# Quantisation and the first feed-forward as one stage: loads with semaphores of their own, tokens turned first, weights in halves, GpSimd's clears moved, two turn banks

### What does this kernel compute?

```python
def absmean_quant(w):
    scale = jnp.mean(jnp.abs(w))
    mask = (jnp.abs(w) >= scale * 0.7).astype(w.dtype)
    return jnp.sign(w) * mask
def _L0_ffn_ref(x, w1, b1, w2, b2):              # w1 1024 x 256, w2 256 x 1024
    h = jnp.einsum('bsd,fd->bsf', x, absmean_quant(w1)) + b1
    h = jax.nn.gelu(h, approximate=False)
    return jnp.einsum('bsf,df->bsd', h, absmean_quant(w2)) + b2
x = x + 0.5 * _L0_ffn_ref(_layernorm(x), ...)    # first stage
x = x + _L0_attn_ref(_layernorm(x), ...)         # 16 heads, causal
x = x + 0.5 * _L0_ffn_ref(_layernorm(x), ...)    # same weights again
...                                              # experts, retention, experts
```

### Which lines change?

The stage `quantize_phase` is gone and its work is part of the first feed-forward's block. The loads of x, of w1 with the identity, of w2 and of the biases have semaphores of their own. VectorE first normalises and splits the first group, TensorE turns it and ScalarE copies it out of PSUM; then VectorE makes each threshold and quantises each weight in two halves, and ScalarE copies the turned w1 while VectorE copies the turned w2 and halves it. TensorE turns w2 after up chunk 1. GpSimd halves the bias, and clears `Kp` after it has added the bias to group 1, and `V` after group 2. The turned tokens use PSUM banks 6 and 7 in turn, not bank 6 alone, in both feed-forwards. Buffers `w1n`, `w2n` and `absw` lie over buffers that attention uses later.

The diff, cut: the removed stage stands above, and the new `sync` issues the same loads in the same order with the semaphores named.

```diff
@@ -97,10 +97,15 @@
     def __init__(self, whole):
         self.flat, self.at = whole[:].rearrange("p e c -> p (e c)"), 0
         self.V = self.place([NT, NH, HP], F32, "p (t h d) -> p t h d", t=NT, h=NH)
+        at = self.at
         self.O = self.place([NT, D], F32, "p (t d) -> p t d", t=NT)
+        self.at = at
+        self.w1n = self.place([NF, D], F32, "p (n d) -> p n d", n=NF)
+        self.w2n = self.place([KD, F0], F32, "p (k f) -> p k f", k=KD)
 
         self.Qp = self.place([STEP_BUFFERS, HG, S], BF16, "p (r h t) -> p r h t", r=STEP_BUFFERS, h=HG)
         self.Kp = self.place([STEP_BUFFERS, HG, S], BF16, "p (r h t) -> p r h t", r=STEP_BUFFERS, h=HG)
+        self.absw = self.flat[:, self.at:self.at + 2 * NF * D].bitcast(F32)
         self.E = self.place([2, HG, 4 * P], F32, "p (n h t) -> p n h t", n=2, h=HG)
         self.wn = self.place([4, KD, D], F32, "p (n k d) -> p n k d", n=4, k=KD)
 
...
+class Quantize:
...
+        self.w_here = [sig("q_w1_loaded"), sig("q_w2_loaded")]
+        self.quant, self.ready2 = sig("q_quantized"), sig("q_w2_ready")
+        self.pe_done, self.act_done = sig("q_sums_then_turns_done"), sig("q_row_sums_then_w1_ready")
+
+    SUMS = (4, 5)
+
+    def turned_bank(self, n):
+
+        return self.m.ps[:, 2 + n, :].bitcast(F16)
+
...
+        sp.dma_start(m.x[:, GT:, :], h[:, GT:, :]).then_inc(self.x_here.sem, 16)
+        for n, w in enumerate((a["L0_attn_Wq"], a["L0_attn_Wk"], a["L0_attn_Wv"], a["L0_attn_Wo"])):
+            sp.dma_start(m.over.wn[:, n], w.rearrange("(c p) d -> p c d", p=P)).then_inc(self.later.sem, 16)
...
+    def gpsimd_bias(self, pool, link):
+        pool.wait_ge(self.bias_here.sem, 32)
+        link(self.nc.gpsimd.tensor_scalar(self.m.b2h[:], self.m.b2h[:], 0.5, None, ALU.mult))
+
+    def gpsimd_clear(self, link, n):
+
+        V, Kp = self.m.over.V, self.m.over.Kp
+        if n == 0:
+            link(self.nc.gpsimd.memset(Kp[QK:QK + PARTS], 1.0))
+        else:
+            link(self.nc.gpsimd.memset(V[:, :, :, HD:HP], 0.0))
+            link(self.nc.gpsimd.memset(V[:, :, :, HD:HD + 1], 1.0))
+
+    def scalar_sums(self, act):
+        for n, w in enumerate((self.w1n, self.w2n)):
+            act.wait_ge(self.w_here[n].sem, 32 - 16 * n)
+            if n == 1:
+                act.wait_ge(self.act_done.sem, 1)
+            self.nc.scalar.activation(self.absw, w.rearrange("p c d -> p (c d)"), ACT.Abs,
+                                      accum_out=self.rows[:, n:n + 1]).then_inc(self.act_done.sem, 1)
+
+    def scalar_w1(self, act):
+        for n in range(2):
+            act.wait_ge(self.pe_done.sem, 3 + n)
+            self.nc.scalar.copy(self.m.w1qT[:, :, n * F0 // 2:(n + 1) * F0 // 2],
+                                self.turned_bank(n).rearrange("p (k f) -> p k f", k=KD)).then_inc(self.act_done.sem, 1)
+
+    def tensor_total(self, pe, n):
+        pe.wait_ge(self.act_done.sem, n + 1)
+        pe.matmul(self.m.ps[:, self.SUMS[n], 0:1], self.m.ones[:], self.rows[:, n:n + 1], start=True,
+                  stop=True).then_inc(self.pe_done.sem, 1)
+
+    def tensor_w1(self, pe):
+        for n in range(2):
+            pe.wait_ge(self.quant.sem, n + 1)
+            for k in range(KD):
+                for j in range(NF // 2):
+                    at = (k * NF // 2 + j) * P
+                    last = pe.transpose(self.turned_bank(n)[:, at:at + P], self.q1[:, n * NF // 2 + j, k * P:(k + 1) * P], self.m.ident16[:])
+            last.then_inc(self.pe_done.sem, 1)
+
+    def tensor_w2(self, pe):
+        for n in range(KD):
+            pe.wait_ge(self.quant.sem, 3 + n)
+            pe.wait_ge(self.act_done.sem, 3 + n)
+            for j in range(NF):
+                last = pe.transpose(self.turned_bank(n)[:, j * P:(j + 1) * P], self.q2[:, n, j * P:(j + 1) * P], self.m.ident16[:])
+            last.then_inc(self.pe_done.sem, 1)
+
+    def vector_first(self, dve, link):
+        link(self.nc.vector.memset(self.m.ones[:], 1.0))
+        dve.wait_ge(self.x_here.sem, 16)
+
+    def vector_ident(self, dve):
+        dve.wait_ge(self.w_here[0].sem, 32)
+        self.nc.vector.tensor_copy(self.m.ident16[:], self.m.ident[:])
+
+    def vector_threshold(self, dve, link, n):
+        t = self.thr[:, n, :]
+        dve.wait_ge(self.pe_done.sem, n + 1)
+        link(self.nc.vector.tensor_scalar(t[:, 0:1], self.m.ps[:, self.SUMS[n], 0:1], 1.0 / (F0 * D), 0.7, ALU.mult, ALU.mult))
+        link(self.nc.vector.tensor_scalar(t[:, 1:2], t[:, 0:1], -1.0, None, ALU.mult))
+
+    def vector_quantize(self, dve, link, n):
+        for half in range(2):
+            if n == 0:
+                w, q = (t[:, half * NF // 2:(half + 1) * NF // 2, :].rearrange("p c d -> p (c d)") for t in (self.w1n, self.q1))
+            else:
+                w, q = self.w2n[:, half, :], self.q2[:, half, :]
+            if n + half > 0:
+                dve.wait_ge(self.quant.sem, 2 * n + half)
+            link(self.nc.vector.tensor_scalar(self.below[:], w, self.thr[:, n, 1:2], None, ALU.is_le))
+            self.nc.vector.scalar_tensor_tensor(out=q, in0=w, scalar=self.thr[:, n, 0:1], in1=self.below[:],
+                                                op0=ALU.is_ge, op1=ALU.subtract).then_inc(self.quant.sem, 1)
+
+    def vector_w2(self, dve):
+        for n in range(KD):
+            dve.wait_ge(self.pe_done.sem, 5 + n)
+            self.nc.vector.tensor_scalar(self.m.w2qT[:, :, n * P:(n + 1) * P], self.turned_bank(n).rearrange("p (f q) -> p f q", f=NF),
+                                         0.5, None, ALU.mult).then_inc(self.ready2.sem, 1)
+
...
+def ffn_phase(nc, m, a, sig, experts=False, begun=False, quantize=False):
...
         y = sb("ffn_y", [P, GT, D], F32)
@@ -348,6 +358,8 @@
                 nc.gpsimd.tensor_tensor(xg, xg, m.b2h[:, None, :].broadcast_to([P, GT, D]), ALU.add).then_inc(biased.sem, 1)
             if not begun:
                 root(0)
+            if quantize:
+                q.gpsimd_bias(pool, link)
             bias(0)
             for n in range(steps):
                 g, f = divmod(n, NF)
@@ -355,6 +367,9 @@
                     root(g + 1)
                 if g + 1 < NG and f == 4:
                     bias(g + 1)
+                if quantize and g < 2 and f == 5:
+                    pool.wait_ge(biased.sem, biased.at(g + 2))
+                    q.gpsimd_clear(link, g)
                 if experts:
 
                     pool.wait_ge(hi.sem, hi.at(n + 1))
@@ -363,6 +378,8 @@
 
         @block.sync
         def _(sp):
+            if quantize:
+                q.sync(sp)
             if experts:
                 for n in range(steps):
                     if n >= RAW:
@@ -382,9 +399,9 @@
             def transposes(g):
                 for part in range(2):
                     pe.wait_ge(split.sem, split.at(2 * g + part + 1))
-                    if 2 * g + part > 0:
-                        pe.wait_ge(tcopied.sem, tcopied.at(2 * g + part))
-                    bank = ps[:, TB, :].bitcast(F16)
+                    if g > 0:
+                        pe.wait_ge(tcopied.sem, tcopied.at(2 * g + part - 1))
+                    bank = ps[:, TB + part, :].bitcast(F16)
                     for k in range(KD):
                         for i in range(GT):
                             j = k * GT + i
@@ -395,6 +412,8 @@
                 g, f = divmod(n, NF)
                 if f == 0:
                     pe.wait_ge(tcopied.sem, tcopied.at(2 * g + 2))
+                if quantize and n in (0, NF // 2):
+                    pe.wait_ge(q.act_done.sem, 3 + 2 * n // NF)
                 if n >= 2:
                     pe.wait_ge(gelu.sem, gelu.at(n - 1))
                 for k in range(KD):
@@ -406,6 +425,8 @@
             def down_chunk(n):
                 g, f = divmod(n, NF)
                 pe.wait_ge(lo.sem, lo.at(n + 1))
+                if quantize and n == 0:
+                    pe.wait_ge(q.ready2.sem, KD)
                 if f == 0 and g >= 2:
                     pe.wait_ge(added.sem, added.at(g - 1))
                 for i in range(GT):
@@ -416,10 +437,18 @@
                                          stop=(f == NF - 1 and part == 1), skip_group_check=True)
                 last.then_inc(down.sem, 1)
 
+            if quantize:
+                pe.wait_ge(chain.sem, chain.at(1))
+                q.tensor_total(pe, 0)
             transposes(0)
+            if quantize:
+                q.tensor_total(pe, 1)
+                q.tensor_w1(pe)
             for n in range(steps + 2):
                 if n < steps:
                     up_chunk(n)
+                    if quantize and n == 1:
+                        q.tensor_w2(pe)
                     if n % NF == 6 and n // NF + 1 < NG:
                         transposes(n // NF + 1)
                 if n >= 2:
@@ -432,6 +461,14 @@
 
         @block.scalar
         def _(act):
+            if quantize:
+                q.scalar_sums(act)
+                for part in range(2):
```

(71 more changed lines are left out.)

### Where does the old version spend its time?

One profiled execution on the slowest core, in us unless ns is written; L12 is line 12 of the kernel. 1 busy time (PEld: TensorE's weight loads), 2 busy tenths in 40 slices (PEclk: granted clock), 3 DMA queues, 4 the chain that ended last, 5 costly groups with the idle time before them and its releaser, 6 DMA issues. The chain is left out here.

```text
span 1579.7 us, 32733 instructions
## 1 busy us (share of the span) xinstructions
PE 1201.6 (76%) x11892; PEld 831.8 (53%) x11892; DVE 1161.8 (74%) x2338; ACT 671.2 (42%) x1532; POOL 566.8 (36%) x759
## 2 busy tenths in 40 slices
PE   2786659999998765538999993888888328999991
PEld 1453424444443533327988881444444228888881
DVE  7656766777772578777888774999899576788774
ACT  1452115666667365525555551111111124565550
POOL 6313410000000266413444442565657412544440
PEclk9997889999999887859999996999999658999996
DMA  4001840343300144312111113101110011111115
GB/s 148 1 1 40 132 109 10 52 56 47 42 2 1 58 134 137 104 54 65 47 40 45 41 41 117 41 27 37 31 34 14 16 59 47 44 43 43 43 41 170
DMA packets 63555, 87.58 MB, mean 55 GB/s; under 512 B 10658, under 2 KB 43490, under 8 KB 63330
## 3 DMA queue, kind: packets, MB, share of 16 engines
q1 hardware_dynamic: 53794, 63.77, 16.2%
q0 software_dynamic: 7488, 20.46, 4.1%
q10 hardware_dynamic: 2176, 2.10, 0.4%
HBM read 63.29 MB, written 22.81 MB: 55 GB/s over the span
## 5 line engine op out<-in xcount | busy, mean ns | idle before, releaser
L1432 ACT ACTIVATE ex_gelu<-ps,ex_biases 128x128 f32<-128x128 f32 x624 | 178.4, 369 | 202.5 <-PE ps L1389 202.5
L838 DVE TENSOR_REDUCE at_max_pieces<-ps 128x1 f32<-128x512 f32 (+3 forms) x384 | 189.9, 550 | 65.6 <-PE ps L686 50.3
L1389 PE MATMUL ps<-ex_gelu_parts,ex_weights 128*128 128x128 f16 x3744 | 223.2, 220 | 0.0
L820 ACT ACTIVATE expert_weights<-ps 128x512 f32<-128x512 f32 (+3 forms) x384 | 173.1, 491 | 114.1 <-PE ps L699 75.6
L1389 PEld LDWEIGHTS ps<-ex_gelu_parts,ex_weights 128*128 128x128 f16 x3744 | 213.5, 98 | 0.0
L1467 DVE COPY ex_weights<-expert_weights 128x2048 f16 (+1 forms) x234 | 199.8, 881 | 0.7 <-issue 0.7
L1365 POOL DMA_INDIRECT moe_out<-ex_out,slot_outputs x78 | 88.9, 1140 | 238.1 <-DVE ex_out L1502 238.1
L1359 POOL DMA_INDIRECT ex_rows<-moe_rows,slot_tokens x78 | 129.9, 1665 | 96.7 <-POOLq L1054 59.7
L150 POOL TENSOR_TENSOR newton<-rstd 128x4 f32<-128x4 f32 x36 | 10.5, 293 | 385.9 <-DVE rstd L144 383.9
L683 PE MATMUL ps<-expert_weights 96*128 96x512 bf16 (+3 forms) x384 | 117.9, 337 | 23.3 <-DVE at_max_pieces L838 16.0
L1389 PE MATMUL ps<-ex_yT,ex_weights 128*128 128x128 f16 x1872 | 121.2, 223 | 15.9 <-DVE ex_yT L1477 15.5
(11 more groups left out here) (249 smaller groups left out, 2198.6 us busy)
## 6 DMA issues: line engine op xcount, KB each, us to landing
ew_raw<-in_L_ffn_W SPq DMA_DIRECT2D x32, 512.0 KB, 3.7
expert_weights<-qk_parts SPq DMA_DIRECT2D x96, 128.0 KB, 6.8
qk_parts<-pr_parts SPq DMA_DIRECT2D x16, 384.0 KB, 2.5
moe_rows<-rt_rows SPq DMA_DIRECT2D x8, 512.0 KB, 3.0
re_expert_rows<-moe_out SPq DMA_DIRECT2D x16, 256.0 KB, 2.7
re_rotation<-in_c_rotation SPq DMA_DIRECT2D x16, 256.0 KB, 2.6
co_rows<-moe_out SPq DMA_DIRECT2D x16, 256.0 KB, 4.8
w_natural<-in_L_ffn_w SPq DMA_DIRECT2D x2, 1024.0 KB, 7.8
```

Of the source, the lines that this page charges most:

```text
L820: nc.scalar.activation(E[:, (s * NU + u) % 2, hh, j * P:GW], ps[:, SB + n % NSB, j * P:GW], ACT.Exp, scale=HD ** -0.5).then_inc(ex.sem, 1)
L838: nc.vector.tensor_reduce(mx[:, s % 2, hh * BT + i, bk:bk + 1], ps[:, max_bank(c), 0:width(pieces[n])], AX.X, ALU.max).then_inc(mxd.sem, 1)
L1389: last = pe.matmul(bank[:, mo * P:(mo + 1) * P], w[:, pw, k, mo * P:(mo + 1) * P], act[:, pa, k, :], start=(k == 0 and n == 0), stop=(k == ...
L1432: last = nc.scalar.activation(g32[:, n, c, :], bank[:, c * P:(c + 1) * P], ACT.Gelu, bias=bb[:, par, n, c:c + 1], scale=scale)
```

### How long did it take before?

| what | us |
|---|---|
| median of three runs | 1579.6 |
| span of the profiled execution | 1579.7 |
| loads and sums of absolute weights, until the first matmul | 0 to 16.35 |
| thresholds, quantising, turning of both weights | 17.04 to 29.02 |
| first group's normalisation, split and turns | 29.34 to 37.21 |
| first low part of a GELU ends | 41.32 |
| first feed-forward, last group's chunks | 102 to 117 |
| second feed-forward, with the experts' weights | about 545 to 670 |
| quantising one weight of 2048 columns: compare, then compare and subtract (VectorE) | 1.29 + 2.35 |
| sum of one weight's absolute values (ScalarE) | 1.91 + 0.19 |

### What was predicted before the run?

It took one line of waits to bound the first 42 us, then VectorE's low parts and TensorE almost equally; -10.8 - 2.9 - 2.5 + 10.3 + 4.1 + 1.5 = -0.3, with slightly earlier chunks 1578.9 us, 8 in 10 between 1571 and 1585.

### What happened to the run time?

New time over old: 0.9841, so faster.

The kernel took 1553.3 us, the median of four runs (1550.87 to 1556.14), against 1579.34 us for the kernel before, measured again beside it: a ratio of 0.9841 with a 95% interval of 0.9822 to 0.9861, which is 25 us (22 to 28) less. The profiled executions had spans of 1552.0 and 1579.7 us.

What follows compares the result with a forecast made beforehand.

Steps and rivals of the forecast that it cites:

- The start: First feed-forward: normalising and splitting move into VectorE's waits; first low part ends near 30.5 us instead of 41.3, 10.8 less.
- The clears: GpSimd's clears, moved behind bias(1) and bias(2), bar VectorE's low parts and are charged in full: 10.3 and 4.1 us.
- a lower clock after the stall: TensorE, idle for ten microseconds at the long clear, may restart at the lower clock: 1.5 us more.
- slip past the long clear: Faster case: low parts pass the long clear wholly or partly, some 10 us stay, 1568 us; faster by over 0.2%: 0.34.
- no slack could absorb a stall: In the chunks, VectorE's low parts and TensorE are almost equally loaded, so a stall is paid; no size of its own.
- The turn banks: VectorE's 1.20 us wait for the second turn shrinks at three boundaries per feed-forward: 2.9 us less, then 2.5 less surely.

### Why was the prediction wrong?

The prediction said 1578.9 us, practically no change, between 1571 and 1585; the kernel took 1553.3. Point by point:

- **The start: right.** It forecast that the first low part of a GELU would end near 30.5 us instead of 41.3, by normalising and splitting the first tokens while weights are still loaded and summed. It ended at 29.6: 11.7 us won, 10.8 forecast. With all of the change but the two turn banks, the kernel took 1568.79 us, 0.9929 of the time before, which is 11 us less (7 to 15). How the 11.7 us divide between the loads' own semaphores, the order of the work, the halves and the stage that is gone was not measured.

- **The clears: the first step that failed.** It charged GpSimd's clears, 10.3 and 4.1 us, in full once they stand among the chunks, and 1.5 us for a lower clock after the stall. They cost 1.4 us: from one boundary of groups to the next it took 19.81 us with the long clear between them and 18.43 with all clears at the start instead. With the clears alone moved in the kernel before, the time was 1581.56 against 1581.93 us, a ratio of 0.9999 (0.9981 to 1.0017). The argument joined two facts that don't add up to the third. A TENSOR_SCALAR had waited for a clear, and the low split, a TENSOR_TENSOR, had waited for GpSimd's addition of the bias. What the chunks hang on is a TENSOR_TENSOR beside a clear, and that pair stood in no row: it runs at its normal 0.69 us inside a clear of 10.77 us. The prediction named this way out ("slip past the long clear") and priced it at 1568 us, but thought it less likely than the charge. The premise that no slack could absorb a stall did not hold everywhere either: in the last group's chunks VectorE stood idle for about 1.0 us before each of the later low parts. The Trainium skill, page "SBUF — State Buffer", section "Who interferes with whom", draws this very line: a VectorE instruction with two SBUF inputs contends with a GpSimd instruction that reads SBUF, not with one that only writes it, while copies, casts and TENSOR_SCALARs that run in a two-port mode contend with GpSimd in any case. By that rule, the trace agrees for these pairs: 3.71 us for the TENSOR_SCALAR beside the clear (0.17 alone), 3.25 us for the split beside the addition (1.22 alone), 0.69 and 1.22 us for TENSOR_TENSORs beside the clear. In which mode the TENSOR_SCALAR ran, no trace here shows.

- **The turn banks: the second step that failed, right in direction and a third of the size.** It took VectorE's own wait for the second turn, 1.20 us, as what a second bank can give, 2.9 and 2.5 us in the two feed-forwards. They gave 6.5 and 8.7. The banks alone took the kernel before to 1565.84 us, ratio 0.9892 (0.9857 to 0.9927), and one bank again put the changed kernel back to 1568.79 us: 15 to 17 us. The wait that mattered was TensorE's, not VectorE's, above all in the second feed-forward. The second turn stood in TensorE's stream ahead of a down chunk and the next up chunk, and waited for a copy that stood in VectorE's stream behind an expert weight's low part: 6.35 us idle at each boundary of the second feed-forward, 3.18 to 3.58 with two banks, and ScalarE's gap behind it 5.33 instead of 8.09 us. In the first feed-forward TensorE's idle time before a turn fell from 2.53 to 1.24 us, which gave 1.3 us at a boundary, close to the 1.20 charged; at one boundary the granted clock behind it was also 1.00 instead of 0.50, and that boundary gave 4.0 us. That the shorter wait kept the clock up is not shown: it was followed by the lower level at 2 of 9 boundaries, the longer one at 8 of 9. The Trainium skill, page "PSUM — Partial Sum Buffer", section "Engine vs sequencer instructions", states that matmuls start and complete in program order. By that rule, the trace agrees: the down chunk began at 571.19 us, directly behind the turn that had been waiting, although GpSimd had begun that chunk's low part at 562.77 us and had made it and two more by 568.56.

- **The sum with measured terms:** -11.7 for the start, -6.5 for the boundaries of the first feed-forward, +1.4 for the clears, -8.7 for the second feed-forward, -25.5 in all, against 25 (22 to 28) measured. The terms come from one traced execution of each kernel, and 2.7 us of them are the clock at one boundary, so part of this close agreement is luck. The outcome has two main causes: the second turn bank (15 to 17 us, from adding it alone and from taking it back alone) and the earlier start of the first feed-forward (11.7 us in the trace). Had only the clears been charged rightly, the forecast would have been 1564; had only the banks been, some 1569; neither alone would have reached 1553.3.

The two halves of the move depend on each other. Moving the clears alone gave nothing, as the stage waited for sums and quantising anyway. In the fused stage, putting them first again held the first scaling back from 10.96 to 18.72 us, and the kernel took 1562.93 us.

### What carries over to other kernels?

Before charging GpSimd's work against VectorE, look for a row with that very pair of instructions: which of them a TENSOR_SCALAR or cast is, which has two inputs in SBUF, and whether GpSimd's reads SBUF or only writes. When a wait goes, price it on the engine whose queue stands behind it, as an in-order queue turns a wait for a free buffer into a wait of all that follows; the wait seen on the engine that makes the copy can be a fraction of it. Work that is off the path before (the clears under the loads) can come onto it through the change itself, so it is worth moving together with the change and not alone.

### What did the runs show of the hardware that was not expected?

- A clear of 10.77 us on GpSimd left VectorE's TENSOR_TENSORs of 128x512 and 128x1024 elements at 0.69 and 1.22 us, in two kernels; a TENSOR_SCALAR of four columns beside a clear ended as the clear did and took 4.31, 3.53 and 1.56 us instead of 0.17.
- An idle time of TensorE of 2.53 us was followed by five microseconds at a granted clock of 0.50 at one boundary of the kernel before; at the same boundary with 1.24 us it stayed at 1.00. The third boundary had 0.66 over five microseconds in both kernels. Over six traces the lower level followed the longer idle time at 8 of 9 boundaries and the shorter at 2 of 9, so the clock doesn't follow from that one idle time alone; what sets it there stays open.
- A cast of 128x1024 elements on VectorE took 0.69 us where it began just ahead of GpSimd's addition (at 30.75 and 30.80 us, before the change) and 2.85 us where the addition had begun first (68.26 and 67.70 us).
- The time of the same kernel before ranged from 1574.94 to 1586.32 us in 14 runs. Differences of a few microseconds between single runs are no evidence.
